# Hybrid block: fewer spills, parts read as views, and the attention's end computed as one sum of three products

### What is the reference?

```python
x = x + deltanet(layernorm(x))                  # gated linear attention, 8 heads x 16
x = x + layernorm(x) @ sign(W_ffn).T
# causal softmax attention with rotary q, k: 16 heads x 8
qkv = layernorm(x) @ qkv_w.T + qkv_b
ctx = softmax(mask(rope(q) @ rope(k).T / sqrt(8))) @ v
x = x + ctx @ proj_w.T + proj_b
out = x + layernorm(x) @ sign(W_ffn).T
```

### What was edited?

The spill of a part takes q and k in one transfer, so a tile has three instead of six; the read of q is cut into three, one for each part, so a tile has six reads instead of four. The first two parts are the upper halves of the float32 words, read through a bf16 view. In the attention's end the context stays in the layout in which the values product leaves it: a matrix of ones and zeros (`den`) spreads the softmax sums over its rows, VectorE inverts and multiplies, and three products of 384 columns are added in one bank, from the turned residual and from the two halves of the context. Their columns are the new residual, its product with the signs, and the centred residual (`folds` = identity, signs, identity less 1/128; `wp` = projection times `folds`, computed once in the kernel). The turning of the residual moves into `mid`. For the last tile the division goes in halves, and five products of heat operands that nothing reads are added (`warm`). Half of the head-masked queries moves from ScalarE to GpSimd. The order strings of all engines change (not shown).

```diff
+        def upper(ap):
+            return ap.bitcast(BF16).rearrange("p n (t k) -> p n t k", k=2)[:, :, :, 1]
+        def rest(c):
+            return roped_qk[:, c % 2, :, 0, :]
...
                 for n in range(PARTS):
-                    sp.wait_ge(part_ready[c], n + 1)
-                    sp.dma_start(k_parts[c, :, n], parts[:, c, n, 1, :]).then_inc(k_spilled[n], 16)
-                    sp.dma_start(q_parts[c, :, n], parts[:, c, n, 0, :]).then_inc(q_spilled[c], 16)
+                    if n < 2:
+                        sp.wait_ge(part_ready[c], n + 1)
+                    else:
+                        sp.wait_ge(res_ready[c], 2)
+                    sp.dma_start(by_row[c, :, n].rearrange("k r t -> r k t"), parts[:, c, n, :, :]).then_inc(spilled[n], 16)
                 def key_part(m):
-                    sp.wait_ge(k_spilled[m], 16 * (c + 1))
+                    sp.wait_ge(spilled[m], 16 * (c + 1))
                     sp.dma_start(ks[m:K_USED:PARTS, c, :, :].rearrange("p h t -> p (h t)"),
-                                 k_parts[c, :, m].rearrange("d h t -> d (h t)").unsqueeze(1)
+                                 scratch[c, 1, m * DA:(m + 1) * DA, :].unsqueeze(0)
+                                 .broadcast_to([PARTS, DA, HA * P])).then_inc(stacked[c], 16)
+                def query_part(m):
+                    sp.dma_start(qs[m * PARTS * DA:(m + 1) * PARTS * DA, c, :, :].rearrange("p h t -> p (h t)"),
+                                 scratch[c, 0, m * DA:(m + 1) * DA, :].unsqueeze(1)
                                  .broadcast_to([DA, PARTS, HA * P])).then_inc(stacked[c], 16)
                 for m in range(PARTS):
                     key_part(m)
-                sp.wait_ge(q_spilled[c], PARTS * 16)
-                sp.dma_start(qs[0:K_USED, c, :, :].rearrange("p h t -> p (h t)"),
-                             q_parts[c].rearrange("d n h t -> (d n) (h t)").unsqueeze(1)
-                             .broadcast_to([DA * PARTS, PARTS, HA * P])).then_inc(stacked[c], 16)
...
+                yield
+                act.wait_ge(made[c], QK_MADE)
+                act.activation(parts[:, c, 0, :, :], upper(qkf[:, c, :, :]), ACT.Copy).then_inc(part_ready[c], 1)
+                yield
+                act.wait_ge(res_ready[c], 1)
+                act.activation(parts[:, c, 1, :, :], upper(rest(c)), ACT.Copy).then_inc(part_ready[c], 1)
                 yield
                 act.wait_ge(product_ps[c], V_PRODUCT)
+                act.activation(xkT[:, c, :], quarter(mid_bank(c), 1), ACT.Copy).then_inc(xkt_ready, 1)
                 act.wait_ge(va_cleared, 2)
                 act.activation(va_pairs[:, c, :, 0:3:2, 0:DA],
...
+                act.wait_ge(fold_ps, c + 1)
+                act.activation(squares[:, c, :], quarter(bank, 2), ACT.Square, scale=float(D),
+                               accum_out=squared[:, c, 4:5]).then_inc(rstd_ready[c], 1)
...
+                pe.wait_ge(xk_ready[c], 1)
+                pe.transpose(quarter(bank, 1), xk[:, c, :], ident).then_inc(product_ps[c], 1)
...
+                pe.wait_ge(am_ready, 2 * C)
+                pe.matmul(ps[:, BK_G, 0:2 * P], w[:, W_PROJ:W_PROJ + D], perm[:, :, :].rearrange("p g r -> p (g r)"),
+                          start=True, stop=True).then_inc(wp_ps, 1)
+                for g in range(2):
+                    yield
+                    if g == 0:
+                        pe.wait_ge(wpt_ready, 1)
+                        pe.wait_ge(folds_ready, 1)
+                        pe.wait_ge(wts_ready, 2)
+                    else:
+                        pe.wait_ge(dec_ready, 2 * C)
+                    pe.matmul(ps[:, (BK_G, BK_E[1])[g], 0:3 * D], wpT[:, g, :], folds[:, :, :].rearrange("p n d -> p (n d)"),
+                              start=True, stop=True).then_inc(wp_ps, 1)
...
+            def warm(c, n):
+                for _ in range(n if c == LAST else 0):
+                    pe.matmul(ps[:, BK_E[1], :], heat[:, 0:P], heat[:, :], start=True, stop=True)
...
-                yield
-                pe.wait_ge(ot_ready, c + 1)
-                for cc in range(2):
-                    mm = pe.transpose(quarter(bank, 2 + cc), oT[:, c, cc, :], ident)
-                mm.then_inc(ctx_ps, 1)
-                yield
-                pe.wait_ge(ctx_ready, c + 1)
-                pe.transpose(quarter(bank, 0), ctxt[:, c, :], ident).then_inc(ct_ps, 1)
-                yield
-                pe.wait_ge(ct_ready, c + 1)
-                pe.matmul(quarter(bank, 1), cT[:, c, :], w[:, W_PROJ:W_PROJ + D], start=True, stop=True).then_inc(proj_ps, 1)
-                yield
-                pe.wait_ge(xk_full, c + 1)
-                pe.transpose(quarter(bank, 2), xk[:, c, :], ident).then_inc(xkt_ps, 1)
+                total = ps[:, bank, 0:3 * D]
+                def divided(n):
+                    pe.wait_ge(ctx_ready, halves_before(c) + n + 1)
+                    for g in range(2)[context(c, n)]:
+                        mm = pe.matmul(total, oT[:, c, g, :], wp[:, g, :], start=False, stop=(g == 1), skip_group_check=True)
+                    return mm
+                for n in range(halves(c)):
+                    yield
+                    if n == 1 and c == LAST:
+                        pe.wait_ge(probs_ready, scores_before(C - 1) + SCORE_GROUPS[LAST])
+                    if n == 1:
+                        warm(c, 2)
+                    pe.wait_ge(ot_ready, halves_before(c) + n + 1)
+                    if c == 0:
+                        pe.wait_ge(den_ready, 1)
+                    if c == LAST and n == 0:
+                        pe.wait_ge(max_done, 2 * sum(MAX_GROUPS))
+                        pe.wait_ge(mt_ready, 4 * C)
+                    pe.matmul(sums_bank(c, n), den[:, :], oT[:, c, context(c, n), :], start=True, stop=True,
+                              skip_group_check=True).then_inc(den_ps, 1)
                 yield
                 pe.wait_ge(xkt_ready, c + 1)
-                pe.matmul(quarter(bank, 3), xkT[:, c, :], sgn[:, :], start=True, stop=True).then_inc(ffn_attn, 1)
-            interleave(PE_ORDER, h=over(keep_busy, 0), b=over(spread_vectors, 0), u=over(setup, 0), f=over(front, 0), k=over(features, 0), d=over(decays, 0), s=over(states, 0),
+                pe.wait_ge(wp_ready, 2)
+                if c < LAST:
+                    pe.wait_ge(inv_ready, halves_before(c) + 1)
+                pe.matmul(total, xkT[:, c, :], folds[:, :, :].rearrange("p n d -> p (n d)"), start=True, stop=False,
+                          skip_group_check=True)
+                for n in range(halves(c) - 1):
+                    divided(n)
+                yield
+                warm(c, 3)
+                divided(halves(c) - 1).then_inc(fold_ps, 1)
+            interleave(PE_ORDER, r=over(end_weights, 0), h=over(keep_busy, 0), b=over(spread_vectors, 0), u=over(setup, 0), f=over(front, 0), k=over(features, 0), d=over(decays, 0), s=over(states, 0),
                        y=over(outputs, *range(C)), **mid_rows(mid), x=over(maxima, *range(C)), t=over(maxima_rows, *range(C)),
                        a=over(attn, *range(C)), v=over(values, *range(C)), e=over(end, *range(C)))
...
+                dve.wait_ge(made[c], QK_MADE)
+                dve.tensor_tensor(rest(c), qkf[:, c, :, :], upper(qkf[:, c, :, :]), ALU.subtract).then_inc(res_ready[c], 1)
+                yield
+                dve.wait_ge(res_ready[c], 1)
+                dve.tensor_tensor(parts[:, c, 2, :, :], rest(c), upper(rest(c)), ALU.subtract).then_inc(res_ready[c], 1)
...
-                dve.wait_ge(ctx_ps, c + 1)
-                cv = ps[:, bank, 2 * P:4 * P].rearrange("p (n r) -> p n r", r=QUAD)[:, :, 0:2 * VW].rearrange(
-                    "p n (k e) -> p n k e", e=VW)
-                dve.reciprocal(crec[:, c, :].rearrange("p (n k) -> p n k", k=2), cv[:, :, :, DA]).then_inc(crec_ready, 1)
-                yield
-                dve.wait_ge(crec_ready, c + 1)
-                for side in range(2):
-                    heads = ctxt[:, c, :].rearrange("p (g k i e) -> p g k i e", g=2, k=2, i=4)[:, :, side]
-                    values = cv[:, :, side, 0:DA].rearrange("p (g i) e -> p g i e", g=2)
-                    sums = crec[:, c, :].rearrange("p (g i k) -> p g i k", g=2, i=4)[:, :, :, side]
-                    ins = dve.tensor_tensor(heads, values, sums.unsqueeze(3).broadcast_to([P, 2, 4, DA]), ALU.mult)
-                ins.then_inc(ctx_ready, 1)
-                yield
-                dve.wait_ge(proj_ps, c + 1)
-                dve.wait_ge(xk_ready[c], 1)
-                dve.scalar_tensor_tensor(xk[:, c, :], quarter(bank, 1), 1.0, xk[:, c, :], ALU.mult, ALU.add,
-                                         accum_out=totals[:, c, 4:5]).then_inc(xk_full, 1)
+                for n in range(halves(c)):
+                    turn = halves_before(c) + n + 1
+                    group = context(c, n)
+                    slot = inv[:, c % 2, group, :]
+                    yield
```

(102 more changed lines are left out.)

109 lines of the change are left out of this document (46 added, 63 removed).

### Where does the old version spend its time?

How to read it: one execution, slowest core, us unless ns; L and a number is a source line. 1 busy time by engine, 2 the same in 40 slices (tenths; PEclk the granted TensorE clock), 3 DMA queues, 4 the chain that set the end, 5 groups by cost and what they waited for, 6 DMA issues and landing times.

```text
span 118.1 us, 3834 instructions; the slowest of 8 cores (115.2 to 118.1 us)
## 1 busy us (share of the span) xinstructions
PE 99.0 (84%) x1195; PEld 66.3 (56%) x1195; DVE 71.8 (61%) x206; ACT 72.6 (62%) x189; POOL 44.4 (38%) x108
## 2 busy tenths in 40 slices
PE   4999949789899699898598879999979999969431
PEld 1556506375657387475366447666646666759220
DVE  4593798996537427851574677798847996110311
ACT  1322597689862635436359666846788989995230
POOL 7700050259632733645323784327032432224000
PEclk9999999999999958999999999999999999999965
DMA  1837998600000000226242124302600000000000
GB/s 38 204 101 169 215 174 162 103 24 0 6 3 6 0 0 14 52 76 136 64 133 75 33 57 126 88 18 62 160 27 6 0 28 6 0 0 6 22 0 22
DMA packets 6815, 7.13 MB, mean 60 GB/s; under 512 B 3851, under 2 KB 5259, under 8 KB 6796
## 3 DMA queue, kind: packets, MB, share of 16 engines
q1 hardware_dynamic: 6506, 6.64, 23.8%
q10 hardware_dynamic: 290, 0.24, 1.0%
HBM read 4.53 MB, written 1.05 MB: 47 GB/s over the span
## 4 chain that ended last, share of the span: by engine, by line
PE 58%; issue 12%; DVE 8%; ACT 7%; DMA 7%; SPq 2%; POOL 2%; DVEq 1%; ACTq 0%; POOLq 0%
PE ps L1180 9%; PE ps L1163 8%; PE ps L1132 6%; PE ps L879 5%; PE ps L1128 5%; DMA qs<-scratch 4%; DMA scratch<-parts 3%; ACT probs_ring L836 2%; PE ps L1091 2%; PE ps L961 2%; PE ps L1093 1%; POOL rstd L582 1%; PE ps L1198 1%; ACT squares L695 1%; PE ps L1204 1%
## 5 line engine op out<-in xcount | busy, mean ns | idle before, releaser
L1519 DVE TENSOR_REDUCE mrow<-ps 128x1 f32<-128x384 f32 (+3 forms) x44 | 26.0, 636 | 7.1 <-PE ps L1132 7.0
L836 ACT ACTIVATE probs_ring<-ps 128x512 f32<-128x512 f32 (+1 forms) x44 | 22.7, 561 | 2.8 <-PE ps L1163 2.6
L1163 PE MATMUL ps<-qs,ks 128*128 128x128 bf16 x160 | 15.0, 219 | 1.9 <-ACT probs_ring L836 1.6
L663 POOL TENSOR_SCALAR_AFFINE_SELECT probs_ring<-probs_ring 128x512 f32<-128x512 f32 x16 | 10.2, 644 | 15.1 <-ACT probs_ring L836 14.9
L1132 PE MATMUL ps<-ks,qs 128*128 128x128 bf16 (+3 forms) x64 | 15.4, 298 | 0.0
L1163 PEld LDWEIGHTS ps<-qs,ks 128*128 128x128 bf16 x160 | 10.7, 97 | 5.9 <-issue 4.9
L1128 PE MATMUL ps<-cbf 128*128 128x128 bf16 (+2 forms) x44 | 10.7, 243 | 2.8 <-DMA qs<-scratch 1.5
L1180 PE MATMUL ps<-probs_ring,va 128*32 128x128 f32 x320 | 11.3, 276 | 0.1
L879 PE MATMUL ps<-heat 128*128 128x512 bf16 x24 | 9.1, 503 | 1.5 <-POOL heat L533 1.5
L824 ACT ACTIVATE qs<-ps 32x512 bf16<-32x512 f32 x16 | 9.0, 586 | 2.0 <-PE ps L1142 1.8
L1180 PEld LDWEIGHTS ps<-probs_ring,va 128*32 128x32 f32 x320 | 8.1, 109 | 1.9 <-issue 1.3
(11 more groups left out here) (207 smaller groups left out, 209.3 us busy)
## 6 DMA issues: line engine op xcount, KB each, us to landing
ks<-scratch SPq DMA_DIRECT2D x12, 96.0 KB
qs<-scratch SPq DMA_DIRECT2D x4, 288.0 KB
qs<-zeros SPq DMA_DIRECT2D x1, 896.0 KB
scratch<-parts SPq DMA_DIRECT2D x24, 32.0 KB, 1.6
cs<-rope SPq DMA_DIRECT2D x2, 256.0 KB
ks<-head_rows SPq DMA_DIRECT2D x1, 512.0 KB
w<-weights SPq DMA_DIRECT2D x1, 384.0 KB, 3.1
ks<-zeros SPq DMA_DIRECT2D x1, 384.0 KB
```

The lines of the kernel that those rows point to most:

```text
L663: pool.affine_select(diagonal, diagonal, [[0, 4], [1, P]], ALU.is_ge, 0.0, base=0, channel_multiplier=-1).then_inc(causal_ready, 1)
L836: act.activation(probs(c, n * m, m), ps[:, score_bank(c, n), 0:m * (c + 1) * P].rearrange("p (m n) -> p m n", m=m), ACT.Exp, scale=SCALE). ...
L1163: mm = pe.matmul(o[:, i, kt, :], ks[:, kt, h, :], qs[:, c, h, :], start=(i == 0 and kt == 0), stop=True, skip_group_check=True)
L1519: dve.tensor_reduce(mrow[:, c, h:h + m], ps[:, bank, 0:m * width].rearrange("p (m k) -> p m k", m=m), AX.X, ALU.max).then_inc(max_done, 1)
```

### What were the times without the change?

| | us |
|---|---|
| median of 3 runs | 119.97 |
| lowest, highest | 118.73, 121.97 |
| the profiled execution's own time | 119.66 |
| its span, slowest core (core 1) | 118.1 |
| spans of the 8 cores | 115.2 to 118.1 |

### Faster or slower?

Change in run time: +12.0%.

The changed kernel takes 133.8 us (median of 4 runs, 133.02 to 134.22), the kernel before 120.27 us beside it: a ratio of 1.120, 95% interval 1.107 to 1.134. It is slower by 12%, where 118.5 us had been forecast.

A forecast was written before the change was run, and what follows sets the result against it. The tail's serial chain and TensorE's load before it were taken to decide: tail -2.4, added columns +3.2, ScalarE/VectorE relief -1.3, first tile's stacking -1.0, sum -1.5 us, so 118.5 us, range 115.2 to 121.2.

The forecast's parts named there:

- fewer spills and a last read of a third of the size let the first maxima begin 1 us earlier: First tile's stacking of q and k, whose one q read took 4.40 us: its maxima begin about 1 us earlier.
- inversion and multiplication on VectorE 0.5 us: In the tail's chain after the last values product: both VectorE operations together take 0.5 us of an estimated 4.1.
- The tail: 2.4 us off the chain: Serial chain from the last context copy to the final add: shortens from 6.55 to 4.1 us, removing 2.4 us.
- The last addition, put at 0.8: In the tail's chain: the last 384-column addition takes 0.8 us of the estimated 4.1.
- TensorE's added columns, 6.5 us, of which half absorbed: TensorE before the tail: 4.8 us for three tiles plus 1.75 for folded weights; half absorbed by idle time, 3.2 charged.
- The rival that all of the columns land on the path, 123.5 us: TensorE limits throughout attention: all 6.5 us land, only the tail's 2.4 returns; about 123.5 us. Slower by over 2%: 0.14.
- The relief of ScalarE and VectorE, 1.3 us: Less ScalarE and VectorE load, with shorter round trips in each tile's end, saves 1.3 us.

### Why was the prediction wrong?

The measured outcome, 12% slower (133.8 us against 120.3), has the stacked reads of q and k as its largest cause: their operands are written to DRAM and read back in another layout before a tile's score maxima can begin. With the old spills (the writes) and reads put back and nothing else, the changed kernel took 127.0 us, 1.073 times the kernel before beside it instead of 1.120. That is 5.7 us, two fifths of the loss; TensorE's wait for the stacked reads fell from 5.5 to 1.1 us on the same core, and the third tile's score maxima began at 74.0 instead of 79.4 us (before: 73.2). The span of core 0 shows the shares: 128.9 us for the changed kernel, 123.1 with the old spills and reads, 120.6 with copies in place of the inversions as well, 115.4 for the kernel before.

1. *Step that failed: fewer spills and a last read of a third of the size let the first maxima begin 1 us earlier.* The sign was wrong. On core 0 the first tile's maxima began at 57.7 us instead of 55.2, after a wait of TensorE of 1.8 us instead of 0.6, and the second's at 66.7 instead of 62.7. I had not counted the reads: they are issued by one sequencer, 0.7 us each, so the last of six went out 1.5 us later than the last of four (51.9 against 50.4 us, first tile). Nor did its third of the size help: in the second tile it landed 5.0 to 6.3 us after its issue on the eight cores, where the whole q read took 4.3 to 4.6 with the old spills and reads put back. With one read of q instead of three the kernel took 129.5 us, 1.093 times the kernel before. The spills were waited for too: the first of the second tile landed 3.8 to 4.6 us after its issue, with the first tile's six reads on the same queue, against 1.7 for the first tile's, and the reads could not start. The Trainium skill (DMA: Bandwidth & Descriptors, section Queues, rings and completion order) says that each DMA engine takes descriptors in ring order and raises the semaphore only after its earlier writes; the trace agrees, 3.0 us with four reads ahead and 4.2 with six on core 0. There the sixteen steps of that spill's semaphore came in groups: eight 1.5 to 1.6 us after its issue, five at 3.0 to 3.3, three at 4.1. Three is also the number of steps in which the changed read of k lands, where the old one landed in eight: its threefold repeat had become the outermost dimension. The prediction has no term for that part of the change. What it costs by itself is not shown, as no run changed it alone.

2. *I looked at the first tile only.* The wait that hurt was the second tile's, 3.3 us on core 0 and 3.8 on the slowest, where the kernel before waited less than 0.6 us on any core. The orders of the engines are fixed: VectorE's third-part subtraction of the next tile stood behind the maxima that waited, so the third tile's three spills were issued from 64.5 to 69.5 us on core 0, where the six of before had gone out from 62.3 to 66.3. After the wait the granted clock was 0.76 over the next 13 us on the slowest core, that is part of it at 1.2 GHz; with the old spills most cores kept 1.00 there.

3. *Step that failed: inversion and multiplication on VectorE 0.5 us.* An inversion of 128x128 took 0.97 us and one of 128x256 1.75 us; a copy of the same shapes took 0.29 and 0.42. The price stood in the trace before: the inversion of 128x64 took 0.53 us and those of 128x16 0.255, 5.7 ns a column, which gives 0.9 and 1.6 us as an estimate. Turning 16 sums a row into 128 or 256 quotients moved the division from the cheap to the costly side. TensorE waited 3.1 us for three of them, and they also stood in front of the last tile's q and k: with the old spills, VectorE of core 0 ended that tile's rotation at 74.4 us and began the sum of its halves at 78.5, with 1.76 us of inversion among the work between. With copies in place of inversions and nothing else (the division left out) the kernel took 131.9 us, 1.111 times the kernel before, which is within the noise of 1.120, since TensorE then waited for the last tile's reads instead; with the old spills and reads put back the copies shortened the cores at full clock by about 2 us. The Trainium skill (VectorE: DVE Perf Modes, section First, the fixed hardware budget) says that reciprocal runs as an iterative divide, with a repeat count of 8; the trace agrees that it is the slower operation, as a copy's columns cost 1.0 ns and an inversion's 6.2 ns (from the differences between the two shapes), and shows nothing of the count.

4. *The tail: 2.4 us off the chain.* The direction held, the size did not: the chain after the last values product took 6.05 us instead of 4.1, and 0.6 us came back. Inversion and multiplication, put at 0.5 us, took 1.27. The last addition, put at 0.8, became two, of 0.80 and 0.66 us, with 0.65 us of heat products between them, and both halves' sums waited for the end of all values products. The tail also ran at a higher clock than before: granted 0.99 over the last 8 us of the slowest core (124 to 132), 0.71 over the last 8 of the kernel before (110 to 118), where a 128-column product took 0.47 us instead of the 0.22 at 1.00. Whether the heat products did that is not shown.

5. *TensorE's added columns, 6.5 us, of which half absorbed.* The work was sized about right: for three tiles 4.8 us were forecast, and with the old spills and reads put back TensorE of core 0 was busy 5.6 us longer from the third tile's maxima to the last values product. The absorption was not: that stretch grew to 41.2 us from 33.8, all the added work and 1.8 us of idle time besides. The rival that all of the columns land on the path, 123.5 us, was nearer in number, but the stacking was not in it either. And the columns are not a plain price: with the old reads back and the inversions gone, leaving out two thirds of each product's columns took 2.6 us of work from this stretch and shortened it by 0.2 us, as TensorE then waited for the last tile's reads, the maxima and the score rows. "The relief of ScalarE and VectorE, 1.3 us" was nothing: VectorE was busy 77.6 us instead of 71.8.

Left open: with the old spills and reads, copies for inversions and 128-column products, the span of core 0 was still 120.0 us against 115.4 before, a third of the loss. From the third tile's maxima to the last tile's it took 15.6 us instead of 12.0. With the old spills and reads put back, the last tile's first spill went out 5.4 us after the third tile's maxima had begun (79.5 against 74.0 us), in the kernel before 1.2 us ahead of them (72.0 against 73.2). Whether the new orders of the engines are that remainder wasn't settled; an order built from the old one brought a stall of its own (137.2 us).

### What carries over to other kernels?

Count the transfers on each side of a dependency and find who waits for the last one: fewer writes bought with more reads on the same queue made every tile's start later. Look at the order of a transfer's dimensions too: the same bytes landed in three steps instead of eight. Price a reshaped operation by its new number of elements per partition with a row of that very operation; a division spread over a matrix is not a copy. In a kernel whose engines follow fixed orders, a late operand costs more than its own wait, so look at each tile, not at the first.

### What did the runs show of the hardware?

- An inversion on VectorE costs 6.2 ns a column beyond its fixed part (1754 ns at 256 columns, 955 at 128), a copy 1.0 ns (420 and 291).
- Six transfers of 32 KB were no slower than three of 64 KB in the same queue: the reads behind them began at 56.5 and 56.4 us (second tile, four reads of the first tile ahead).
- A 96 KB read with its threefold repeat as the outermost dimension landed in three steps of its semaphore, 4.2 us after its issue; with the repeat inside in eight steps, 2.7 us after (second read of k, second tile, core 0). The 288 KB read behind such reads landed after 5.3 to 6.6 us instead of 4.3 to 4.6 (eight cores).
- A 64 KB spill landed 1.7 us after its issue with no read ahead, 3.0 with four and 4.2 with six (core 0).
- Multiplying 128x256 by a column took GpSimd 0.93 us, where ScalarE's scaled copy of the same shape took 0.495 in the kernel before.
